# Attention over a graph mask: the turn of two units moves from the transfer queue to TensorE, and the residual loads change their place

## What was changed

The list `SPILLING` names the groups whose second unit still goes through DRAM; groups 0 and 5 are not in it. In these two groups TensorE turns that unit, as it already does in the last group: its first half is copied by VectorE, its second by ScalarE. The counts of the semaphores follow the list. The loads of the first batch of the residual, so far ahead of the transfers of group 1 in SyncE's queue, stand behind them. VectorE's order of work stays, with the copy in the place that it has in the last group.

```diff
+SPILLING = (1, 2, 3, 4, 6, 7, 8, 9, 10)
...
 def spilled(u):
-    return u % GROUP_UNITS == SPILLED and u < LAST_UNITS
+    return u % GROUP_UNITS == SPILLED and u // GROUP_UNITS in SPILLING
+
+def spills(n):
+    return sum(m < n for m in SPILLING)
...
             def spill_blocks(n):
-                sp.wait_ge(blocks_done, n + 1)
-                if n > 0:
-                    sp.wait_ge(fill_ld, DMA * GH * n)
+                sp.wait_ge(blocks_done, spills(n) + 1)
+                if spills(n) > 0:
+                    sp.wait_ge(fill_ld, DMA * GH * spills(n))
...
             def fill_turned(n):
...
-                sp.wait_ge(spill_st, DMA * GH * (n + 1))
+                sp.wait_ge(spill_st, DMA * GH * (spills(n) + 1))
...
             stack_k(KC - 1, 0)
-            spill_blocks(0)
             stack_k(KC - 1, 1)
-            fill_turned(0)
             stack_k(KC - 1, 2)
...
+            spill_and_fill(1)
             load_x_res(sp, 0, xr_ld[0])
-            spill_and_fill(1)
             spill_and_fill(2)
...
                 stack_q1(j)
-                if j == 1:
-                    spill_blocks(5)
-                if j == 2:
-                    fill_turned(5)
             spill_and_fill(6)
...
 (ScalarE)
             stage_full(EARLY_BLOCKS + 1)
+            move(SPILLED, 1)
             move(2, 0)
...
-                if n == GROUPS - 2:
-                    move(u + 9, 1)
+                if n + 1 < GROUPS and n + 1 not in SPILLING:
+                    move(u + GROUP_UNITS + SPILLED, 1)
...
 (VectorE)
-                if n < GROUPS - 1:
+                if n in SPILLING:
                     turn_probs(u + SPILLED)
                 masked_max(u + 4)
-                if n == GROUPS - 1:
-                    move_pt(u + 1, 0)
+                if n not in SPILLING:
+                    move_pt(u + SPILLED, 0)
...
 (TensorE)
             def wait_moved(units, half):
...
-                pe.wait_ge(fill_ld, DMA * GH * sum(spilled(u) for u in range(units)))
+                if spills(units // GROUP_UNITS) > 0:
+                    pe.wait_ge(fill_ld, DMA * GH * spills(units // GROUP_UNITS))
...
                 turn_probs(u, 1)
-                if n == GROUPS - 1:
-                    turn_probs(u + 1, 0)
-                    turn_probs(u + 1, 1)
+                if n not in SPILLING:
+                    turn_probs(u + SPILLED, 0)
+                    turn_probs(u + SPILLED, 1)
```

More of the change, by code:

```diff
@@ L796, in masked_max @@
                 if spilled(u - P_SLOTS):
-                    dve.wait_ge(blocks_done, u // GROUP_UNITS + 1)
+                    dve.wait_ge(blocks_done, spills(u // GROUP_UNITS) + 1)
                 elif u >= P_SLOTS:
@@ L812, in turn_probs @@
             def turn_probs(u):
-                n = u // GROUP_UNITS
                 dve.wait_ge(exp_done, u + 1)
-                if n > 0:
-                    dve.wait_ge(spill_st, DMA * GH * n)
+                if spills(u // GROUP_UNITS) > 0:
+                    dve.wait_ge(spill_st, DMA * GH * spills(u // GROUP_UNITS))
                 nc.vector.transpose(blocks[:].rearrange("p (c k j) -> p c k j", c=GH, k=NT),
```

## What the kernel has to compute

```python
# x (8, 1024, 384), adj (8, 1024, 1024), H = 12, HD = 32
h = jnp.maximum(_layernorm(x, axis=-1), 0.0)
q = _split_heads(h @ Wq + bq)
k = _split_heads(h @ Wk + bk)
v = _split_heads(h @ Wv + bv)
scores = jnp.einsum('bhqd,bhkd->bhqk', q, k) / sqrt(HD)
scores = scores + beta * adj_e
scores = jnp.where(adj_e > 0, scores, -9e15)
probs = softmax(scores, axis=-1)
out = jnp.einsum('bhqk,bhkd->bhqd', probs, v)
x = x + out.transpose(0, 2, 1, 3).reshape(...)
```

## Baseline

| what | value |
|---|---|
| time, median of 3 runs | 241.76 us (239.17 to 242.13) |
| the profiled execution, its own time | 240.85 us |
| span of the profile (slowest core) | 238.4 us (cores 233.0 to 238.4 us) |
| TensorE (PE) busy | 221.3 us, 93% |
| VectorE (DVE) busy | 198.7 us, 83% |
| ScalarE (ACT) busy | 182.1 us, 76% |
| GpSimd (POOL) busy | 144.3 us, 61% |
| chain that ended last, largest shares | PE 49%, SPq 22%, DMA 11%, POOL 8%, issue 6% |
| transfers `turned<-blocks` | 44 of 128 KB, 3.8 us from issue to landing |
| transfers `pT<-turned` | 44 of 128 KB, 2.8 us |

### Its profile

The page is one execution under the profiler, slowest core; times in us unless marked ns, Lnnn a source line. Parts: engine busy times, 40 slices in busy tenths (PEclk is TensorE's granted clock), DMA queues, the critical chain, the costliest instruction groups (busy, mean ns, idle before and its releaser), DMA issues.

```text
span 238.4 us, 5491 instructions; the slowest of 8 cores (233.0 to 238.4 us)
## 1 busy us (share of the span) xinstructions
PE 221.3 (93%) x1960; PEld 175.5 (74%) x1960; DVE 198.7 (83%) x352; ACT 182.1 (76%) x331; POOL 144.3 (61%) x181
## 2 busy tenths in 40 slices
PE   7799999999779869999999988899999999999994
PEld 7687899988647747778767765577677877678783
DVE  2789972869929959999999978798899999999762
ACT  2366320689929949999999987897999999899870
POOL 1222799729999100169199949990999590097750
PEclk9999999999979999999999999999999999999999
DMA  5993599998754554174558889756607475364221
GB/s 122 274 329 48 113 254 250 227 249 163 195 124 75 109 102 111 40 143 90 128 99 202 174 203 224 134 83 137 132 0 117 130 107 122 50 124 87 42 61 44
DMA packets 66038, 32.29 MB, mean 135 GB/s; under 512 B 55958, under 2 KB 59548, under 8 KB 66012
## 3 DMA queue, kind: packets, MB, share of 16 engines
q1 hardware_dynamic: 61740, 23.95, 47.4%
q0 software_dynamic: 4272, 8.00, 14.4%
HBM read 15.12 MB, written 7.38 MB: 94 GB/s over the span
## 4 chain that ended last, share of the span: by engine, by line
PE 49%; SPq 22%; DMA 11%; POOL 8%; issue 6%; DVE 2%; ACT 1%; DVEq 0%; POOLq 0%
PE ps_t L1028 19%; SPq L326 12%; PE ps_s L1008 11%; PE ps_o L1050 11%; DMA turned<-blocks 5%; SPq L338 5%; PE ps_s L962 4%; DMA w_raw<-in_L_gnn_Wk 3%; POOL x_res L289 3%; DMA pT<-turned 3%; SPq L289 2%; SPq L351 2%; POOL m_tmp L514 2%; PE ps_s L1062 2%; POOL mask L516 1%
## 5 line engine op out<-in xcount | busy, mean ns | idle before, releaser
L807 DVE CUSTOM_DVE_ANT_0 prob<-ps_s,mask 128x1024 f32<-128x1024 f32 x96 | 115.3, 1217 | 17.6 <-PE ps_s L1008 14.4
L614 ACT ACTIVATE prob<-prob,nmax 128x1024 f32<-128x1024 f32 x96 | 110.7, 1157 | 12.2 <-DVE nmax L807 12.2
L1028 PE MATMUL ps_t<-ident,prob 128*128 128x128 f32 x680 | 85.8, 273 | 0.6 <-DVE pT L829 0.4
L1028 PEld LDWEIGHTS ps_t<-ident,prob 128*128 128x128 f32 x680 | 77.8, 141 | 10.7 <-issue 0.8
L626 ACT COPY pT<-ps_t 128x512 f32<-128x512 f32 x109 | 61.2, 584 | 17.9 <-PE ps_t L1028 17.5
L1008 PE MATMUL ps_s<-ks,qs 96*128 96x512 f32 x192 | 63.0, 428 | 2.2 <-DMA qs<-xb 1.4
L1050 PE MATMUL ps_o<-pT,v 128*32 128x256 f32 x704 | 44.2, 393 | 8.2 <-DMA pT<-turned 5.1
L829 DVE COPY pT<-ps_t 128x512 f32<-128x512 f32 x61 | 41.1, 677 | 2.7 <-PE ps_t L1028 2.3
L1008 PEld LDWEIGHTS ps_s<-ks,qs 96*128 96x128 f32 x192 | 30.8, 189 | 14.4 <-issue 8.6
L1050 PEld LDWEIGHTS ps_o<-pT,v 128*32 128x32 f32 x704 | 22.2, 112 | 25.3 <-issue 15.3
L514 POOL TENSOR_SCALAR m_tmp<-mask 128x512 f32<-128x512 f32 x12 | 23.2, 1933 | 10.0 <-DMA mask<-in_adj 8.6
(11 more groups left out here) (76 smaller groups left out, 176.7 us busy)
## 6 DMA issues: line engine op xcount, KB each, us to landing
turned<-blocks SPq DMA_DIRECT2D x44, 128.0 KB, 3.8
pT<-turned SPq DMA_DIRECT2D x44, 128.0 KB, 2.8
ks<-k_stage SPq DMA_DIRECT2D x36, 128.0 KB, 4.8
mask<-in_adj POOLq DMA_DIRECT2D x6, 512.0 KB, 6.2
qs<-xb POOLq DMA_DIRECT2D x36, 64.0 KB, 4.0
qs<-xb SPq DMA_DIRECT2D x12, 192.0 KB, 4.1
out<-x_res POOLq DMA_DIRECT2D x40, 32.0 KB, 2.9
mask<-in_adj SPq DMA_DIRECT2D x2, 512.0 KB, 8.7
```

The source lines that it names most:

```text
L614: nc.scalar.activation(p[:], p[:], ACT.Exp, bias=nmax[pair % 2][:, s, h:h + 1], scale=-1.0, accum_out=rsum[pair % 2][:, h % GH, h // GH, s ...
L807: nc.vector.tensor_tensor_reduce(out=prob[u % P_SLOTS][:], in0=ps_s[:, b:b + 2, :], in1=mask[t % (2 * PAIR)][:].rearrange("p (a n) -> p a ...
L1028: last = nc.tensor.transpose(ps_t[TURN[u, half] % T_BANKS][:, 0, P * k:P * (k + 1)], prob[u % P_SLOTS][:, cols], ident[:])
```

## Timing with the edit

The edit saved 3.8% of the run time.

The kernel with the change takes 231.74 us (median of 4 runs, 230.78 to 233.38) against 241.76 us; the ratio is 0.962, with an interval of 0.952 to 0.973. The forecast was 235.0 us (231.0 to 239.5). Some executions, whatever the kernel, fall into a slower state, and the times and ratios here are of the others alone.

What follows compares the result with a forecast made beforehand. TensorE was taken to bound the kernel between 60 and 228 us. Waits of 4.5 + 2.95 + 2.1 = 9.5 us, less 1.9 us of transposes and 1 us for new waits, gave 6.6 us: 241.8 becomes 235.0 us, range 231.0 to 239.5.

Steps and rivals of the forecast that it cites:

- The bound: Whole kernel, 60 to 228 us: TensorE sets the pace; savings count where it waited, added work on it counts in full.
- a net gain of 6.6 us: Whole kernel: waits of 9.5 us removed, less 1.9 us of transposes and 1 us for new waits; 241.8 becomes 235.
- In group 1 [...] TensorE idles 2.95 us: Group 1, at 85.62 us: TensorE's wait disappears because the turned blocks' transfers, put before the residual loads, start about 8 us sooner.
- So the wait and its aftermath cost about 4.5 us: Group 0's first product with the values: 2.81 us idle, then 32 matmuls in 3.58 us instead of 1.93; all disappears.
- Giving each wait its own cure: Groups 0, 1 and 5: three waits of TensorE counted separately and summed, 4.5 + 2.95 + 2.1 = 9.5 us.
- 2.1 us of waits against 0.9 us of transposes: Group 5: reload wait 0.71 us and last query stack's 1.37 us disappear; added transposes cost 0.9 to 1.0 us.
- The price of the transposes: Groups 0 and 5: eight added transposes on TensorE in each, 0.9 to 1.0 us a group, 1.9 us in all.
- the 1 us allowed for new waits on ScalarE and VectorE: Both engines run within 5% of full in steady groups and their copies change, so 1 us for small new waits.
- The counter-case: Group 2's and later reloads: the earlier TensorE only meets them earlier, the added 1.9 us falls in full; 243 us.

## Review

### Why the prediction was right, and which terms were off

The main cause of the gain is that TensorE no longer waits for the reload of group 1's turned unit, and that its clock no longer falls around that wait. In the kernel before, the stacked keys, group 0's transfers and twelve residual loads stood ahead of group 1's transfers in one queue, which sends in program order. These left at 72 to 74 us though their blocks were ready near 65 us; on the eight cores TensorE waited 1.26 to 5.26 us for the reload. The steps from the product of group 0 to that of group 1, and on to group 2, took 17.7 and 15.7 us (median of the cores), and take 14.1 each after: 5.2 us. The proof is the reverse: with the changed kernel and group 1's transfers merely held until about 71 us, TensorE waited 3.16 to 5.03 us again, the product after the wait took up to 3.64 us instead of 1.93, and the time was 236.9 us. By the ratios to the kernel before, that is 0.988 against 0.962 for the change, so the lateness is worth 2.6% of 240 us, about 6 us of the 9 (3.8%) that the change brings.

- **The bound was right.** The forecast held that TensorE sets the pace from 60 to 228 us and that only its waits are worth removing. Its busy time stayed (221.3 and 221.1 us) and the span fell from 238.4 to 230.2 us.
- **The direction and the range were right, the size was low:** a net gain of 6.6 us was forecast, 10.0 us came between the medians (ratio 0.962, interval 0.952 to 0.973), with 231.74 us near the low end of the range. That the total fell in the range although its shares were wrong is in part luck: the change cures both waits, whichever of its parts does it.
- **"In group 1 [...] TensorE idles 2.95 us": this term was too small.** It was sized from the slowest core alone and without a clock loss. Other cores waited up to 5.26 us there, and on the five cores where the clock fell after this wait the next step grew by 1.6 to 2.5 us (on core 6, 98.8 - 82.3 = 16.5 us against 14.07).
- **"So the wait and its aftermath cost about 4.5 us" in group 0: the wait was real, but it was not group 0's to give back in full.** Group 1's product starts when its reload has landed, at 83.6 us before (median), where TensorE without a wait is there at 78.3 us. So what TensorE lost at group 0 mostly came off its wait at group 1: that was 1.26 to 2.95 us on the four cores whose clock fell at the first wait, and 3.33 to 5.26 us on the other four. With the first wait gone and group 1's transfers held, the products of groups 1 and 2 started at 82.7 and 98.8 us, nearly as late as in the kernel before (83.6 and 99.1). With group 0 on TensorE alone, the kernel took 231.57 us; with only the loads moved, and group 0's round trip kept, 233.26 us. In that second kernel seven cores of eight still waited 0.26 to 1.11 us there, at full clock. In the kernel before, the clock fell behind the first wait on four cores and behind the second on five, one of them at both.
- **Giving each wait its own cure was the step that failed.** The forecast summed a share for group 0's transfers and a share for the moved loads. They are two ways to the same end, since either lets group 1's transfers start near 66 us. One alone gave 3.2%, the other 2.4%, and the changed kernel with the loads put back ahead took 231.09 us, as fast as the whole change. Without group 0's transfers the queue has sent the keys by 55 to 58 us, and the loads fit in before group 1's blocks are ready.
- **Group 5 (2.1 us of waits against 0.9 us of transposes) was about right by itself:** alone it gave a ratio of 0.996 (0.991 to 1.000), about 1.1 us. On top of group 0 it is not to be seen in the time (231.57 us with group 0 alone, 231.09 us with both groups, the loads ahead in either). The waits near 144 and 150 us are gone after, but later reloads still cost 0.64 us at 150.90 and 1.22 us at 166.33.
- **The price of the transposes was right:** the step with the eight added transposes takes 14.95 us where its neighbours take 14.07, so 0.88 us. (The forecast gives 1.83 to 2.0 us for sixteen; the row that it names has 2.00 us alone.) The first three steps from product to product take 14.1 us each, so nothing of the 1 us allowed for new waits on ScalarE and VectorE is seen there; the waits after 150 us were not taken apart for it.
- **The counter-case did not come.** It was that TensorE only meets the next reloads earlier, for 243 us (241.8 and 1.9 make 243.7). Group 2's transfers, now right behind the loads, leave at 80.56 us and their reload at 86.39, 6 us ahead of the product that starts at 92.58 without a wait.

That the clock falls through a wait for a transfer, so that the work behind it starts slow, is also what the Trainium skill describes in "TensorE: Matmul & The Clock Gate", section "HAM oscillation — how this bites in real kernels". The trace agrees: on core 6 of the kernel before, a wait of 3.62 us is followed by a granted clock of 0.50, and the 32 matmuls take 3.64 us instead of 1.93.

The rest of the gain shows in the starts of the products (medians of the eight cores). Group 2's product starts 6.7 us sooner than before (92.4 against 99.1 us). Group 4's starts 5.8 us sooner (121.4 against 127.2), behind group 5's added transposes, group 5's 8.0 us (135.6 against 143.6) and group 10's 7.9 us (209.0 against 216.9). So about 2 us come at group 5, some 1.3 us less its transposes, where group 5 alone gave 1.1. The two profiled executions are 8.7 us apart (240.85 and 232.12); what the medians of all runs have beyond that is in no trace.

Not settled: why the first wait was 1.4 to 2.8 us in the profile before and mostly about 1 us or less in the kernel with the loads alone moved. The place of the loads does not explain it, since on seven cores of the kernel before they are sent only when group 0's product has started (on core 6 from 65.43 us on, the product at 64.57).

### What to carry to other kernels

When transfers share one issuing queue, ask of each what stands ahead of it and when its data is ready: a transfer with a deadline goes ahead of loads that are needed only 40 us later (sent from 73 us and used at 113 us here), or the queue is thinned so that those loads fall into its idle time. Two cures of one backlog don't add up, so size the backlog once, as the time that the late transfer misses its user by, and look at every core, not the slowest alone. To a wait of some microseconds on TensorE add what the clock may cost after it, here about 2 us more where it fell.

### What was not expected of the hardware

- The time to issue adds up in one queue. In the kernel before, the twelve residual loads held SyncE's queue for 6.28 us on the slowest core, some 0.5 us each, where one lands 2.4 us after its issue (median). Four transfers to `turned` held it for some 3 us, about 0.75 us each, and one lands after 3.6 us in the kernel after. The Trainium skill, "DMA: Bandwidth & Descriptors", section "Issuing engines are not separate DMA queues", calls the time to initiate a transfer usually small beside the transfer. Here it is about a fifth of each, but the next transfer stands behind all of them, and the order of issue alone was worth 2.4%.
- The clock did not fall after every wait of like length. On core 0 of the kernel before, an idle of 2.21 us was followed by a granted clock of 0.50; on core 4 an idle of 2.40 us was followed by a clock of 1.00. After the waits of 0.26 to 1.11 us at group 0 in the kernel with only the loads moved, the product took 1.93 us, so the clock had not fallen.
